# Graph attention layer on one core: V of the second chunk behind the first scores, and the first unit's places set anew

## The diff under test

V of chunk 1 leaves the start lists of TensorE and ScalarE and enters the first unit: its matmuls stand behind the first half (three of four parts) and the second half of step 0's scores, its copies behind the exponentials of step 0 and of the first half of step 1. Other tags of the first unit get new places. No work is added or removed, and the `*_AT` tables stay as they are.

```diff
 PE_START = (... "K0.1", "K1.1",
-            "M1.0", "Q0.1", "Q1.1", "N.0", "V0.1", "V1.1")
+            "M1.0", "Q0.1", "Q1.1", "N.0")
 ACT_START = (...
-             "sq_Q.0", "Q0.1", "Q1.1", "high_Q.1", "x_eps.2", "V0.1", "V1.1", "h01.2", "h23.2", "sq_K.1", "sq_Q.1")
+             "sq_Q.0", "Q0.1", "Q1.1", "high_Q.1", "x_eps.2", "h01.2", "h23.2", "sq_K.1", "sq_Q.1")
-PE_FIRST = {"N.1": (0, 2), "T0.2": (1, 0),
+PE_FIRST = {"V0a.1": (0, 0), "V0b.1": (0, 0), "V1a.1": (0, 0), "V1b.1": (0, 1), "N.1": (0, 2), "T0.2": (1, 0),
...
-ACT_FIRST = {"T0.2": (1, 0), "x_eps.3": (1, 0),
+ACT_FIRST = {"V0.1": (0, 1), "V1.1": (1, 0), "T0.2": (1, 0), "x_eps.3": (1, 0),
...
```

More of the change, by code:

```diff
@@ L85 @@
          "k0_2": 22, "xres": 22, "k0_3": 23, "rows6": 25, "cols7": 25, "rows7": 27, "y": 27, "vg0": 28, "cols0": 29}
-PE_FIRST = {"N.1": (0, 2), "T0.2": (1, 0), "T1.2": (1, 1), "K0a.2": (1, 1), "K0b.2": (1, 1), "M2.0": (1, 2),
[9 rows of a table removed]
-ACT_FIRST = {"T0.2": (1, 0), "x_eps.3": (1, 0), "T1.2": (1, 0), "sign2.0": (1, 1), "K0.2": (2, 0), "K1.2": (2, 0),
[8 rows of a table removed]
-             "sign6": (26, 1), "high_K": (26, 1), "sq_K": (27, 1), "x_eps": (27, 1), "V0": (28, 1),
-             "sign7": (29, 1), "sq_Q": (30, 0), "V1": (31, 0), "h01": (31, 0), "h23": (31, 0)}
-DVE_FIRST = {"N.1": (0, 0), "xs01.3": (0, 1), "xs23.3": (0, 1), "x_agg.3": (1, 0), "M2.0": (1, 0), "M3.0": (4, 0),
[4 rows of a table removed]
-POOL_FIRST = {"x_pow.3": (0, 2), "res.2": (1, 0), "low_K.2": (1, 1), "low_K.3": (2, 2), "res.3": (2, 2),
[4 rows of a table removed]
-SP_FIRST = {"cols3.0": 2, "rows3.0": 4, "cols4.0": 8, "K.2": 12, "rows4.0": 14, "x.4": 15, "cols5.0": 15, "k.2": 20,
[5 rows of a table removed]
+PE_FIRST = {"V0a.1": (0, 0), "V0b.1": (0, 0), "V1a.1": (0, 0), "V1b.1": (0, 1), "N.1": (0, 2), "T0.2": (1, 0),
[10 rows of a table added]
+ACT_FIRST = {"V0.1": (0, 1), "V1.1": (1, 0), "T0.2": (1, 0), "x_eps.3": (1, 0), "T1.2": (1, 0), "sign2.0": (1, 1),
[11 rows of a table added]
+DVE_FIRST = {"N.1": (0, 0), "xs01.3": (0, 1), "xs23.3": (0, 1), "x_agg.3": (1, 0), "M2.0": (1, 1), "M3.0": (4, 0),
[4 rows of a table added]
+POOL_FIRST = {"x_pow.3": (0, 2), "res.2": (1, 0), "low_K.2": (1, 0), "low_K.3": (2, 2), "res.3": (2, 2),
[4 rows of a table added]
+SP_FIRST = {"cols3.0": 2, "rows3.0": 4, "K.2": 8, "cols4.0": 8, "rows4.0": 14, "x.4": 15, "cols5.0": 15, "k.2": 20,
[5 rows of a table added]
 PE_START = ("M0.0", "T0.0", "T1.0", "K0.0", "K1.0", "Q0.0", "Q1.0", "V0.0", "V1.0", "bo", "T0.1", "T1.1", "K0.1", "K1.1",
-            "M1.0", "Q0.1", "Q1.1", "N.0", "V0.1", "V1.1")
+            "M1.0", "Q0.1", "Q1.1", "N.0")
 ACT_START = ("sign0.0", "x_eps.0", "h01.0", "h23.0", "bias", "T0.0", "T1.0", "x_eps.1", "K0.0", "K1.0", "high_K.0", "h01.1",
              "Q0.0", "Q1.0", "high_Q.0", "h23.1", "V0.0", "V1.0", "sq_K.0", "T0.1", "T1.1", "sign1.0", "K0.1", "K1.1", "high_K.1",
-             "sq_Q.0", "Q0.1", "Q1.1", "high_Q.1", "x_eps.2", "V0.1", "V1.1", "h01.2", "h23.2", "sq_K.1", "sq_Q.1")
+             "sq_Q.0", "Q0.1", "Q1.1", "high_Q.1", "x_eps.2", "h01.2", "h23.2", "sq_K.1", "sq_Q.1")
 DVE_START = ("xs01.0", "xs23.0", "x_agg.0", "M0.0", "xs01.1", "xs23.1", "x_agg.1", "consts", "bo", "M1.0", "xs01.2", "xs23.2",
```

## The computation

```python
h = jnp.maximum(_layernorm(x, axis=-1), 0.0)
allowed = (adj > 0) | (jnp.swapaxes(adj, 1, 2) > 0) | eye
q, k, v = jnp.split(h @ Wqkv.T + bqkv, 3, axis=-1)      # then split into heads
scores = jnp.einsum('bhqd,bhkd->bhqk', q / np.sqrt(32), k)
attn = softmax(jnp.where(allowed[:, None], scores, -jnp.inf), axis=-1)
ctx = jnp.einsum('bhqk,bhkd->bhqd', attn, v)
t = _layernorm(h + ctx @ Wo.T + bo, ln1_g, ln1_b)
ff = jax.nn.relu(t @ W1.T + b1) @ W2.T + b2
out = x + _layernorm(t + ff, ln2_g, ln2_b)
```

## The kernel as it stood

| what | before |
| --- | --- |
| time, median of 3 (lowest to highest) | 4087.56 us (4085.94 to 4088.04) |
| profiled execution: its own time / its span | 4087.57 us / 4085.7 us |
| granted TensorE clock over the span | 0.988 |
| busy: TensorE / GpSimd / VectorE / ScalarE | 95% / 84% / 81% / 75% |
| the chain that ended last, by engine | TensorE 66%, VectorE 16%, ScalarE 9%, issue 4% |

### Its profile

The page is one execution under the profiler, slowest core; times in us unless marked ns, Lnnn a source line. Parts: engine busy times, 40 slices in busy tenths (PEclk is TensorE's granted clock), DMA queues, the critical chain, the costliest instruction groups (busy, mean ns, idle before and its releaser), DMA issues.

```text
span 4085.7 us, 62795 instructions
## 1 busy us (share of the span) xinstructions
PE 3893.3 (95%) x22148; PEld 1674.1 (41%) x22148; DVE 3292.5 (81%) x5620; ACT 3074.0 (75%) x5698; POOL 3442.6 (84%) x1737
## 2 busy tenths in 40 slices
PE   6799999999999999999999999999999999999996
PEld 3234444444444434444434444434444444333333
DVE  3688888888888888888888888888888888888873
ACT  5687777877777887777787777777777877667762
POOL 3688988889888888888888988888988889888785
PEclk9999999999999999999999999999999999999998
DMA  7644364434534446334554335533354443523200
GB/s 214 200 151 128 103 165 142 126 122 129 159 120 133 128 134 174 107 110 134 149 158 128 114 104 159 167 123 120 120 156 139 129 124 120 149 91 96 88 21 16
DMA packets 441947, 526.03 MB, mean 129 GB/s; under 512 B 22305, under 2 KB 352033, under 8 KB 441633
## 3 DMA queue, kind: packets, MB, share of 16 engines
q1 hardware_dynamic: 441632, 522.02, 43.1%
HBM read 404.50 MB, written 117.44 MB: 128 GB/s over the span
## 4 chain that ended last, share of the span: by engine, by line
PE 66%; DVE 16%; ACT 9%; issue 4%; DMA 2%; POOL 1%; SPq 1%; DVEq 0%; POOLq 0%; ACTq 0%
PE ctx_ps L837 20%; PE slot L807 15%; DVE probs L1214 12%; PE bank L877 10%; PE den_ps L820 8%; ACT slot L1119 6%; PE bank L773 4%; PE bank L868 3%; PE bank L781 2%; DVE mask L1195 2%; PE bank L851 2%; ACT cols_sign L989 1%; DMA adj_cols<-in_adj 1%; PE bank L753 1%; POOL pairs L1514 1%
## 5 line engine op out<-in xcount | busy, mean ns | idle before, releaser
L1214 DVE TENSOR_TENSOR probs<-slot,mask 128x512 f32<-128x512 f32 x4096 | 2569.2, 682 | 636.2 <-ACT slot L1119 595.9
L1514 POOL TENSOR_TENSOR pairs<-probs 128x1024 f32<-128x1024 f32 x1024 | 2418.0, 2376 | 430.0 <-DVE probs L1214 417.0
L1119 ACT ACTIVATE slot<-slot 128x512 f32<-128x512 f32 x4096 | 2155.7, 586 | 810.1 <-PE slot L807 803.4
L807 PE MATMUL slot<-q_stack,k_stack 128*128 128x512 f16 x4096 | 1232.7, 384 | 94.5 <-DVE probs L1214 86.1
L837 PE MATMUL ctx_ps<-probs,v_sb 128*32 128x512 f32 x8192 | 994.8, 604 | 0.0
L807 PEld LDWEIGHTS slot<-q_stack,k_stack 128*128 128x128 f16 x4096 | 356.8, 97 | 1113.6 <-DVE probs L1214 710.6
L868 PE MATMUL bank<-yT,w_sb 128*128 128x512 f32 x1024 | 510.2, 602 | 9.4 <-ACT yT L1068 1.2
L877 PE MATMUL bank<-w_sb,mlp 128*128 128x256 f32 x2048 | 495.4, 383 | 0.6 <-DVE mask L1195 0.4
L820 PE MATMUL den_ps<-pairs,ones 128*32 128x512 f32 x3584 | 462.8, 595 | 5.6 <-POOL pairs L1514 5.6
L877 PEld LDWEIGHTS bank<-w_sb,mlp 128*128 128x128 f32 x2048 | 382.6, 190 | 98.7 <-issue 26.4
L837 PEld LDWEIGHTS ctx_ps<-probs,v_sb 128*32 128x32 f32 x8192 | 217.7, 110 | 451.3 <-issue 354.0
(11 more groups left out here) (105 smaller groups left out, 2330.3 us busy)
## 6 DMA issues: line engine op xcount, KB each, us to landing
adj_cols<-in_adj SPq DMA_DIRECT2D x256, 512.0 KB, 3.6
adj_rows<-in_adj SPq DMA_DIRECT2D x256, 512.0 KB, 4.7
qk_dram<-mlp SPq DMA_DIRECT2D x64, 512.0 KB, 4.4
q_stack<-qk_dram SPq DMA_DIRECT2D x256, 128.0 KB, 4.2
k_stack<-qk_dram SPq DMA_DIRECT2D x56, 512.0 KB, 7.7
yT<-in_x SPq DMA_DIRECT2D x33, 512.0 KB, 3.9
qk_dram<-mlp SPq DMA_DIRECT2D x64, 256.0 KB, 2.5
y<-h_dram SPq DMA_DIRECT2D x32, 512.0 KB, 5.5
```

Of the source, the lines that this page charges most:

```text
L807: pe.matmul(slots[half][:, e, :], k_stack[:, h, kt * P:(kt + 1) * P], q_stack[:, h, :], start=True, stop=True).then_inc(scored, 1)
L1119: act.activation(slots[half][:, e, :], slots[half][:, e, :], ACT.Exp, scale=EXP_SCALE) \
L1214: dve.tensor_tensor(probs[:, s % PR, j, :], slots[half][:, e, :], mask[:, at, :], ALU.mult) \
L1514: gp.tensor_tensor(pairs[:, m % 2, heads], probs[:, a, heads], probs[:, a + 1, heads], ALU.add) \
```

## Measured

Change in run time: +0.2%.

| | before | after |
| --- | --- | --- |
| time, median (lowest to highest) | 4090.44 us (4085.94 to 4098.11) | 4098.51 us (4088.96 to 4106.77) |
| ratio, 95% interval | | 1.002 (1.001 to 1.0029) |
| profiled execution: its own time / span | 4087.57 / 4085.7 us | 4096.61 / 4094.8 us |
| granted clock over the span | 0.988 | 0.987 |

Slower by 0.2%, about 8 us. The medians hold ten executions of each kernel. The three of before that stood ahead of the prediction (median 4087.56 us) lay at the low end of what that kernel does. Here and in the experiments the ratios and their intervals compare all executions of two kernels, and differ from the quotient of the two medians by up to 0.0007.

What follows compares the result with a forecast made beforehand. TensorE, busy 2918 of 3000 us from the second unit on, was taken as the bound, so only the start and first unit could gain: 2 + 0.5 + 0.3 = 2.8, less 0.9, about 2 us; forecast 4085.3 us, range 4080.5 to 4088.5.

Steps and rivals of the forecast that it cites:

- The later moves I take as neutral: First unit, the moves after the early ones: claimed to neither gain nor lose time; no size was given.
- V behind the scores gains little, as the norm sums wait for its copy: Start: exponentials begin about 1.5 us earlier, but norm sums wait for V's first copy and run at about 54.6 us.
- the 0.3 us counted: Start of the kernel: the part of the exponentials' earlier beginning that was counted as surviving, 0.3 us.
- Two us from mask piece 4: Step 6, VectorE: piece ahead of the second half, operands there about 2 us before 90.8 us; gain 2 us.
- 0.5 from piece 2: First unit, VectorE: mask piece 2 a half-step later, VectorE multiplies instead of waiting 4.2 us; gain 0.5 us.
- the slack behind them gives back perhaps a third: Behind the early gains of 2.8 us: slack takes back 0.9 us, leaving about 2 us in all.
- The slower way that was named: V's copies hold up banks, low half of K delays GpSimd's pairs: some 2 us each, about 4092 us; slower, chance 0.02.

## Review

### Why the prediction was wrong

Here a step is one of the 32 of the first unit, and the lag is how much later its first exponential starts than in the trace of the kernel before.

**Outcome.** Forecast were 4085.3 us, at most 4088.5, and no change beyond 0.2% at 0.91. Measured were 4098.51 us and a ratio of 1.002 (1.001 to 1.0029): slower, by 8.1 us, which is at the very bound of 0.2%. Of the 13.2 us between forecast and time, 2.9 are the base (4087.56 us taken, 4090.44 measured), 2.3 a gain that did not come, and 8.1 a loss that the forecast did not hold.

**The main cause.** Moves late in the first unit. Three of them (Q of chunk 3 behind mask piece 7, the scaling of the context behind mask piece M2, mask piece M5 a half-step later), put alone into the kernel before, raised the time by 6.5 us (ratio 1.0018, 1.0009 to 1.0027), and with them taken out of the changed kernel it fell by 5.6 us, to 1.0007 of before (0.9998 to 1.0016). That the three together carry most of the loss is shown. How much each costs in time is not:
- Q now takes the same PSUM bank as mask piece 7, and TensorE waits 2.78 us for VectorE to drain it. The lag jumps by 1.7 us at that step, and by 3.4 us where the clock fell behind a wait of 2.35 us. A part of the jump is Q's own work, which no longer stands ahead of the step before; net of it the loss is 1.2 and 2.1 us. It came in all four profiled executions with this move and in none of the other seven. Alone the move took 4093.58 us (1.0006, 0.9997 to 1.0015), 2.5 us above before.
- The scaling meets a pair sum of GpSimd and takes 1.63 us in place of 0.67: 1.5 to 1.7 us lost at step 21, in all four executions with this move and in none without. Alone it took 4090.29 us (1.0000, 0.9991 to 1.0009), and three steps on its trace had its lead of 1.9 us back, as it lacked a stretch at the lower clock that the trace of before has there. So this is a loss at one step of the trace, and no cost in time is shown.
- M5 was not run alone. In the trace of the three moves the lag grew by 0.3 us over the last eight steps, so no loss of it is seen there.

**The rest of the change costs something too.** Two kernels without the three late moves, one with all other moves of the change and one with the moves of the first ten steps alone, took 4092.93 and 4094.46 us. Their 22 executions have a mean of 4093.5 us, against 4090.7 us over all 103 of before: 2.8 us more, with a standard error of 0.9. Which of the early moves this is, no run settles: V alone and mask piece 4 alone lie within 1.3 us of before, and mask piece 2, the low half of K and the order of the loads and stores were never run alone.

**A third loss, shown by the trace alone.** ScalarE's copy of V0, now ahead of the second half of step 28, waits 0.62 to 1.30 us for TensorE. With that move and V1b's, steps 24 to 32 lost 2.3 to 4.2 us in three of three executions; with both (and four small moves of steps 10 to 15) taken back they lost nothing. The time did not fall with it (4094.46 us without the moves, 4092.93 with them).

**"The later moves I take as neutral."** This is the step that failed. They were never costed, though each was of the kind that the prediction did cost at the start: what bank does the moved piece share, and who drains it. In place of nothing the three moves measured 6.5 us together. That reasoning, applied to step 12, finds the wait of 2.78 us.

**V behind the scores gains little, as the norm sums wait for its copy.** Right in its mechanism. In the trace with V moved alone the exponentials began at 51.59 us in place of 53.32, the norm sums at 54.17 in place of 53.56, and the kernel took 4091.59 us against 4090.77. The start of the exponentials varies by itself, though: without this move it fell between 52.12 and 54.21 us. What the five executions with the move lose from there to step 2 is always 2.1 to 2.2 us, so nothing is left of the 0.3 us counted.

**Two us from mask piece 4, 0.5 from piece 2.** The reading behind the 2 us was wrong: the operands of piece 4 were not there about 2 us before 90.8 us. Its rows landed at 90.3 us in the trace of before, so 0.5 us was to be had there. In the first trace of the changed kernel they landed at 88.9 us, and 3.0 us were won from step 6 to 8; the four executions with all early moves won 0.7 to 3.0 us there, mask piece 4 moved alone won 1.0 us behind a wait of 1.97 us on the transfer, and kernels without the move 0.1 to 1.0 us. So the size seen in that first trace was partly luck. The gain of piece 2 was not tested by itself. And the lead does not reach the time: with the early moves alone the kernel took 4094.46 us (1.0009, 1.0000 to 1.0018). The step "the slack behind them gives back perhaps a third" failed too; no run here showed a time that can be told below before. The forecast of 4085.3 us also stands 2.3 us below its base, where the sum gives 1.9.

**The slower way that was named.** V's copies and the low half of K ahead of the pairs, together 4092 us. The trace with V moved alone shows no loss of 2 us at step 8 (+0.2 us) or behind it. The low half of K was not run alone; the four executions with it moved lead by 0.4 to 3.1 us at step 8. So this way does not show in the traces, and it is not where most of the loss lies.

**The base and the range.** 4087.56 us from three executions was low: over 103 executions the kernel before ran from 4082.3 to 4098.1 us, with medians of 4090.4 to 4091.3 in the groups. Two of its executions were alike within 0.2 us over the first unit and 10.0 us apart at the end. A range of 8 us was narrower than the spread of one kernel.

**What stays open.** The losses of single moves do not add up to the time: the three late moves cost 6.5 us together, and Q and the scaling 2.5 and -0.7 us when alone, each difference uncertain by about 3.7 us; the trace of the three is 2.1 us behind at the end of the first unit. The other 4 us are not located. Some of the rest goes with the granted clock: a second execution of the changed kernel had 0.74 of full clock over 160 to 200 us against 0.91 before, and lagged by 8.5 us behind unit 0 in place of 3.0. Whether the new order makes such stretches likelier, or how often they come, no run settles. The Trainium skill, "TensorE: Matmul & The Clock Gate", section "What's actually happening", says that the window in which the gate looks at the engine's activity is not tied to the start of the kernel; that two executions of one order slowed at different places would fit that, and no run here tests it.

### What to carry to other kernels

Where a list of places is set anew, cost every move in it, the small late ones too: for each, which buffer the piece now shares and with whom, what its engine does while it waits, and what runs beside it. Before counting on a piece that is moved ahead, look for the landing of every transfer that it reads. A trace can show a loss of 1.5 us that ten executions cannot, if the lag at a fixed instruction is compared step by step; but ask of each jump whether it comes back with the same move, what was won just ahead of it, and whether it is the reference trace that moved. Such a loss need not reach the time. Before a range is given, ask how far two executions of the same kernel lie apart.

### What the runs showed of the hardware

- A VectorE product of two SBUF tiles took 0.67 us when it began 0.15 us ahead of a GpSimd sum and 1.63 us when it came during one; the GpSimd sum took 2.75 us in place of 2.35 in the first case. It was so in all eleven profiled executions.
- Two executions of one program differed by 0.2 us over the first 220 us and by 10 us at the end; three others with the same order up to step 11 led the first by 1.1 to 1.9 us at step 10.
- The same 16 records of P times V took 1.92 us at full clock, and 2.82 and 3.01 us where the lower level fell in.
